# Places and collection weights of a mixture of experts as outer products, with half of the dispatch's products on GpSimd

### Which function is being tuned?

```python
top_k_probs, ei = jax.lax.top_k(pb, K)                 # K = 2 of E = 16
pos = jnp.cumsum(one_hot, axis=0) * one_hot            # place in the chosen expert
...
buf = jnp.zeros((E, cap, C), xb.dtype)                 # cap = 8
buf = buf.at[ei2.ravel(), pos.ravel()].set(xr, mode='drop')
...
h = jax.nn.silu(gg) * h                                # each expert on its places
o = jnp.einsum('enh,ehc->enc', h, w_proj)
...
out = eo_b[ei_b, pos_b]                                # collect; a place over 7 is clipped
return jnp.sum(tk_b[..., None] * out, axis=1)
```

### Which lines change?

Instead of comparing slot numbers, a token's one-hot row of 16 experts is multiplied by a one-hot row of 8 places; each product is one operation of 128x512 with both inputs broadcast. For the dispatch VectorE makes the first expert's product, GpSimd the second's, and VectorE adds them. For the collection the one-hot rows of the experts are first multiplied by the probabilities, and VectorE makes both products and adds them. The three early groups of weights are made every other turn of the experts' loop, and GpSimd's memset of the column of ones waits for all eight groups.

```diff
+        def crossed(eng, to, picked, places, n):
+            js = slice(n * TPG, (n + 1) * TPG)
+            four = [P, TPG, E0, CAP]
+            return eng.tensor_tensor(to.rearrange("p (q e s) -> p q e s", q=TPG, e=E0),
+                                     picked[:, js].unsqueeze(3).to_broadcast(four),
+                                     places[:, js].unsqueeze(2).to_broadcast(four), ALU.mult)
...
             phase_end(pool, 4)
+            for n in range(NG):
+                after(pool, "places", n - 2)
+                crossed(pool, ring[2][n % 2][:], oh2, kept2, n).then_inc(S("second_places"), 1)
             phase_end(pool, 5)
...
-            after(pool, "weights_turned", AHEAD - 1)
+            after(pool, "weights_turned", NG - 1)
             pool.memset(V[:, :, C:C + 1], 1.0).then_inc(S("ones"), 1)
...
-                own(stt(sc, i, float(CAP), rc, ALU.mult, ALU.add))
-                own(tsc(sc, sc, 100.0 * CAP, None, ALU.add))
-                own(stt(sd, sc, 1.0, rb, ALU.add, ALU.mult))
-                own(tsc(sd, sd, -1.0, None, ALU.add))
+                own(tt(place, iota8, bc(rc, CAP), ALU.is_equal))
+                own.do(tt(kept, place, bc(rb, CAP), ALU.mult))
...
+            def first_places(n, u):
+                after(dve, "dispatched", n - 2)
+                own.do(crossed(dve, ring[1][u][:], oh1, kept1, n))
+
             def places(n, u):
-                after(dve, "dispatched", n - 2)
-                for q in range(TPG):
-                    j = n * TPG + q
-                    own.do(tsc(ring[2][u][:, q * C:(q + 1) * C], iota[:], sd1[:, ds(j, 1)], None, ALU.is_equal))
+                dve.wait_ge(S("second_places"), n + 1)
                 own.sync()
-                for q in range(TPG):
-                    j = n * TPG + q
-                    cs = slice(q * C, (q + 1) * C)
-                    last = stt(ring[1][u][:, cs], iota[:], sd2[:, ds(j, 1)], ring[2][u][:, cs], ALU.is_equal, ALU.add)
-                last.then_inc(S("places"), 1)
-
-            in_order((places, 0))
+                tt(ring[1][u][:], ring[1][u][:], ring[2][u][:], ALU.add).then_inc(S("places"), 1)
+
+            in_order((first_places, 0), (places, 1))
             phase_end(dve, 5)
+
+            def weights_of(n, to, other):
+                own.do(crossed(dve, to, oh1, place1, n))
+                own(crossed(dve, other, oh2, place2, n))
+                return tt(to, to, other, ALU.add)
...
+            own.do(tt(oh1, oh1, bc(m1, E0), ALU.mult))
+            own.do(tt(oh2, oh2, bc(m2, E0), ALU.mult))
             dve.wait_ge(s_ctxk, 16)
             ctx_stats(0)
...
-                for j in range(2 * p, min(2 * p + 2, AHEAD * TPG)):
-                    cs, ws = slice(j % TPG * C, (j % TPG + 1) * C), slice(j * C, (j + 1) * C)
-                    own.do(tsc(ahead[:, ws], iota[:], sc1[:, j:j + 1], m1[:, j:j + 1], ALU.is_equal, ALU.mult))
-                    own.do(tsc(ring[2][0][:, cs], iota[:], sc2[:, j:j + 1], m2[:, j:j + 1], ALU.is_equal, ALU.mult))
-                    if j % TPG == TPG - 1:
-                        ws = slice(j // TPG * 512, (j // TPG + 1) * 512)
-                        own.sync()
-                        tt(ahead[:, ws], ahead[:, ws], ring[2][0][:], ALU.add)
+                if p % 2 and p // 2 < AHEAD:
+                    weights_of(p // 2, ahead[p // 2], ring[2][0][:])
...
-                for q in range(TPG):
-                    j = n * TPG + q
-                    cs = slice(q * C, (q + 1) * C)
-                    own.do(tsc(ring[0][u][:, cs], iota[:], sc1[:, ds(j, 1)], m1[:, ds(j, 1)], ALU.is_equal, ALU.mult))
-                    own.do(tsc(ring[1][u][:, cs], iota[:], sc2[:, ds(j, 1)], m2[:, ds(j, 1)], ALU.is_equal, ALU.mult))
-                own.sync()
-                tt(ring[0][u][:], ring[0][u][:], ring[1][u][:], ALU.add).then_inc(S("weights"), 1)
+                weights_of(n, ring[0][u][:], ring[1][u][:]).then_inc(S("weights"), 1)
```

More of the change, by code:

```diff
@@ L237, in program @@
         rt = sb("rt", [P, 12, NT])
-        (m1, m2, i1, i2, sd1, sd2, sc1, sc2, ra, rb, rc, rd) = (rt[:, i, :] for i in range(12))
+        (m1, m2, i1, i2, ra, rb, rc, rd) = (rt[:, i, :] for i in range(8))
+        place1, place2, kept1, kept2 = (R7[:, 5 * NT * E0 + i * NT * CAP:5 * NT * E0 + (i + 1) * NT * CAP]
+                                        .rearrange("p (j s) -> p j s", s=CAP) for i in range(4))
         s_ctx, s_w, s_wsq, s_l0, s_l1, s_cond, s_ctxk, s_out = (
@@ L290, in program @@
         AHEAD = 3
-        ahead = R7[:, 0:AHEAD * 512]
+        ahead = [R7[:, i * 512:(i + 1) * 512] for i in (0, 1, 4)]
+        def crossed(eng, to, picked, places, n):
[4 more added lines that the diff above has]
+                                     places[:, js].unsqueeze(2).to_broadcast(four), ALU.mult)
         COUNTED = {"NAMF": ("z_stats", "z_rstd", "z_z"), "KAMF": ("z_turned", "z_zT"),
@@ L574, in dve_rest @@
             own.do(tt(bvu[:], bank[7][:, 0:C], ROW["bu"], ALU.add))
-            for k, (oh, i, sd, sc) in enumerate(((oh1, i1, sd1, sc1), (oh2, i2, sd2, sc2))):
+            iota8 = iota[:, 0:CAP].unsqueeze(1).to_broadcast([P, NT, CAP])
+            for k, (oh, place, kept) in enumerate(((oh1, place1, kept1), (oh2, place2, kept2))):
                 ps = bank[k][:].rearrange("p (j e) -> p j e", e=E0)
@@ L1082, in turn_collect @@
                 for q in range(TPG):
-                    w = ahead[:, n * 512:(n + 1) * 512] if n < AHEAD else ring[0][u][:]
+                    w = ahead[n] if n < AHEAD else ring[0][u][:]
                     last = pe.transpose(bank[u][:, q * C:(q + 1) * C], w[:, q * C:(q + 1) * C], ident[:])
```

### Where does the old version spend its time?

How to read it: one execution, slowest core, us unless ns; L and a number is a source line. 1 busy time by engine, 2 the same in 40 slices (tenths; PEclk the granted TensorE clock), 3 DMA queues, 4 the chain that set the end, 5 groups by cost and what they waited for, 6 DMA issues and landing times.

```text
span 1170.7 us, 33469 instructions
## 1 busy us (share of the span) xinstructions
PE 959.9 (82%) x10733; PEld 760.6 (65%) x10733; DVE 779.4 (67%) x3177; ACT 588.4 (50%) x1766; POOL 497.0 (42%) x1000
## 2 busy tenths in 40 slices
PE   2789999999999979677826757567569999999998
PEld 1667777777777767433614545455358888888887
DVE  7855566555555544687799989989955555555555
ACT  5544444444444444256578888788652222222222
POOL 2299777777776213012285674856850000000000
PEclk9855555555555555588977878978759999999999
DMA  5000000000000010103100000000000000000000
GB/s 188 1 1 0 0 0 0 0 0 0 0 0 0 0 55 1 72 1 126 55 1 2 1 1 2 1 1 1 1 0 1 9 9 9 6 3 9 9 9 9
DMA packets 3878, 17.14 MB, mean 15 GB/s; under 512 B 1008, under 2 KB 1136, under 8 KB 3056
## 3 DMA queue, kind: packets, MB, share of 16 engines
q1 hardware_dynamic: 3824, 16.52, 3.7%
HBM read 14.42 MB, written 2.10 MB: 14 GB/s over the span
## 4 chain that ended last, share of the span: by engine, by line
PE 30%; DVE 14%; POOL 7%; ACT 4%; issue 3%; ACTq 0%; DVEq 0%; POOLq 0%; PEldq 0%
PE bank L1204 15%; PE bank L1197 10%; DVE bn L446 2%; DVE R L727 2%; POOL rs L459 2%; POOL rs L502 1%; DVE mv L450 1%; POOL ring L511 1%; DVE ring L715 1%; PE bank L1155 1%; DVE ring L600 1%; POOL ve L458 1%; PE bank L1168 1%; POOL nm L457 1%; PE bank L1124 1%
## 5 line engine op out<-in xcount | busy, mean ns | idle before, releaser
L970 ACT ACTIVATE ring<-bank 128x512 f32<-128x512 f32 x128 | 76.6, 598 | 216.9 <-PE bank L1204 210.5
L1204 PE MATMUL bank<-zT_high_,weights_halves 128*128 x512 | 165.6, 405 | 6.5 <-DVEq L313 3.3
L789 DVE TENSOR_TENSOR ring<-ring,bank 128x512 f32<-128x512 f32 x128 | 88.0, 687 | 69.5 <-PE bank L1204 56.8
L1686 PEld LDWEIGHTS bank<-awb,W1B 128*128 128x128 f16 x4096 | 119.0, 104 | 22.2 <-issue 21.5
L1686 PE MATMUL bank<-awb,W1B 128*128 128x4 f16 x4096 | 129.6, 167 | 0.4 <-DVE awb L1540 0.4
L1197 PEld LDWEIGHTS bank<-W1B,ring 128*128 128x128 f32 x1024 | 123.1, 192 | 4.7
L1197 PE MATMUL bank<-W1B,ring 128*128 128x128 f32 x1024 | 123.4, 275 | 0.0
L777 DVE SCALAR_TENSOR_TENSOR X<-bank,R,X 128x128 f32 x256 | 72.1, 345 | 63.8 <-PE bank L1197 63.8
L1204 PEld LDWEIGHTS bank<-zT_high_,weights_halves 128*128 128x128 f32 x512 | 93.1, 191 | 24.0 <-issue 7.2
L1204 PE MATMUL bank<-zT_low,weights_halves 128*128 x256 | 100.9, 394 | 0.0
L1625 ACT ACTIVATE h<-bank,b_h 128x32 f32<-128x32 f32 x128 | 36.8, 288 | 110.9 <-PE bank L1704 110.9
(11 more groups left out here) (374 smaller groups left out, 2337.9 us busy)
## 6 DMA issues: line engine op xcount, KB each, us to landing
X<-x_dram SPq DMA_DIRECT2D x4, 512.0 KB, 5.6
R<-ctxT_dram SPq DMA_DIRECT2D x1, 2048.0 KB, 12.4
R<-ctx_tok_dram SPq DMA_DIRECT2D x1, 2048.0 KB, 7.7
R<-condb_dram SPq DMA_DIRECT2D x1, 2048.0 KB, 7.6
W1B<-wgu_dram SPq DMA_DIRECT2D x1, 2048.0 KB, 12.1
out_dram<-X SPq DMA_DIRECT2D x8, 256.0 KB, 2.0
W1B<-wgf_dram SPq DMA_DIRECT2D x1, 1024.0 KB, 4.7
W1B<-wdn_dram SPq DMA_DIRECT2D x1, 1024.0 KB, 15.3
```

Source lines behind the costliest of these rows:

```text
L789: tt(ring[2 + f][e % 2][:], ring[f][e % 2][:], bank[2 + f][:], ALU.mult).then_inc(S("prod"), 1)
L970: act.activation(ring[f][e % 2][:], bank[f][:], ACT.Silu).then_inc(S("ffn_silu"), 1)
L1204: last = mm(ps, wgu2[w_][:, e, at:at + P], zT2[z_][:, ds(n * 512, 512)], start=(i == 0), stop=(i == 2))
L1686: last = mm(psC[g][:, 4 * p:4 * p + 4], EWp[i][:, g * (BG // 2) + p, :], awb[g][:, 2 * p:2 * p + 2, :].rearrange("p b k -> p (b k)"), star ...
```

### What were the times without the change?

| what | us |
|---|---|
| median of three runs | 1178.56 |
| profiled execution: its time, its span | 1172.38, 1170.7 |
| dispatch, 493.30 to 513.00: VectorE, TensorE, ScalarE, GpSimd busy | 15.57, 11.22, 9.94, 0 of 19.70 |
| experts, 513 to 546: VectorE, TensorE, ScalarE, GpSimd busy | 27.55, 25.82, 18.19, 10.03 of 33.00 |
| collection, 546 to 573.8: VectorE, TensorE, ScalarE, GpSimd busy | 21.44, 22.10, 18.89, 6.35 of 27.80 |
| L649, a 128x128 compare and multiply on VectorE, most often | 0.34 |
| L501, a 128x4 addition on GpSimd, most often | 0.23 |
| L493 and L511, 128x512 operations of two inputs on GpSimd, mean | 1.264, 1.268 |

### What was predicted before the run?

The prediction took VectorE to set the pace where the change acts, with GpSimd and VectorE excluding each other. Its terms, +4.4 - 3.6 - 0.35 + 0.5 = +0.95 us, gave about 1179 us, range 1171.5 to 1184.5.

### Did it help?

The kernel now needs 0.68% more time.

The changed kernel takes 1182.21 us (median of nine runs, 1180.77 to 1188.52); the kernel before took 1175.98 us in nine runs (1171.91 to 1179.41). The ratio of the means, 1184.36 to 1176.39, is 1.0068, with a 95% interval of 1.0044 to 1.0092: slower by about 0.7%. Four of the changed kernel's nine runs took 1186.57 to 1188.52 us and five 1180.77 to 1182.21; the profiled one took 1181.15, and nothing here shows what made the four longer.

A forecast was written before the change was run, and what follows sets the result against it.

The forecast's parts named there:

- an outcome that was given 0.17: Whole kernel: slower by over 0.3%, chance 0.17; within 0.3% had 0.62 and faster by over 0.3% had 0.21.
- the sum of what VectorE and GpSimd exclude each other from: Dispatch turn: two VectorE operations and GpSimd's product added, not overlapped, 2.5 us a group; overlapped on paper about 1.35 us.
- a loss of 4.4 us: Dispatch: 0.55 us more a group than before, for eight groups 4.4 us lost.
- two-input operations of the two engines exclude each other: Dispatch: VectorE and GpSimd operations block each other, as when a 0.34 us compare took 1.38 beside GpSimd's 1.26.
- The slow case: Dispatch: GpSimd's product takes twice as long with its broadcast inputs, giving about 1188 us for the kernel.
- The collection was to give back 3.6 us: Collection: weights fall from about 3 us to 2.6 to 3 a group, VectorE keeps up with TensorE, 3.6 us gained.
- The small operations ahead of the dispatch: Last step before the dispatch: it loses small operations, 0.35 us gained.
- The two extra products ahead of the experts: Start of the experts' stage: two more products, of which 0.5 us shows as a cost.

### Why was the prediction right about the range and wrong about the dispatch?

The forecast was about 1179 us, no change being the likeliest, with 1171.5 to 1184.5 as its range. The measured time, 1182.21 us, lies in the range, but the kernel is slower by 0.7% (ratio 1.0068, 1.0044 to 1.0092), an outcome that was given 0.17. That it stayed in the range is luck: the forecast was added to 1178.56 us for the kernel before, which then took 1175.98, and on the base of 1178.56 the measured ratio would have given 1186.6 us.

**Main cause.** The dispatch stage became 11.92 us longer (19.78 to 31.70 us), because VectorE's next product waits for TensorE and is issued ahead of an addition that is ready. With two buffers this makes a chain: TensorE's group, VectorE's product, its addition, TensorE's next group, 3.67 us a turn instead of 1.96. With the addition issued ahead of the product, and nothing else changed, the stage took 21.58 us and the kernel 1171.29 us, ratio 0.9978 (0.9968 to 0.9987) to the kernel before. With a third buffer and the order as it was, the stage took 21.60 us and the kernel 1171.77 us, ratio 0.9974 (0.9964 to 0.9984).

**The step that failed.** The prediction took a turn of the dispatch to be the sum of what VectorE and GpSimd exclude each other from, 0.6 + 0.6 + 1.26 = 2.5 us, and so a loss of 4.4 us. It priced the engines' work and did not follow the waits through the new order, though the diff shows it: VectorE's product for a group waits for TensorE's group two back, and is issued ahead of the addition for the group one back. The turn was 3.67 us and the loss 11.92. In that turn GpSimd's product ran while VectorE was waiting for TensorE, so that their blocking cost nothing there. With GpSimd's product moved to VectorE the stage got longer still, 34.75 us. The Trainium skill (PSUM — Partial Sum Buffer, Engine vs sequencer instructions) says that VectorE's queue is strictly first in, first out; the trace agrees, with a ready addition held up behind 2.18 us of a product's wait.

**The clock, left out of the forecast.** In both kernels TensorE had stood idle ahead of the dispatch and began its first group at a granted clock of 0.50, the lower of the two levels, 1.2 GHz. Before, it worked its first two groups on end, 4.04 us, and from about 500 us on the clock was at the upper level, 2.4 GHz (0.97 from 499.60 to 509.40). In the chain it was idle for 1.59 us of each 3.67, and the clock stayed at 0.50 until the last two groups, which came on end and in the second of which it rose. So the mean of the stage was 0.57 against 0.83 before, and a group's dispatch took 2.08 us instead of the 1.16 of the later groups before. With four more 128x128 products a group in TensorE's idle time, the stage's clock was 0.84, the dispatch of a group from the third on 1.16 us, and a turn 2.75 us. So 0.92 us of a turn is the clock's, on top of the chain.

**The blocking itself is there.** The forecast that two-input operations of the two engines exclude each other held where they meet: with the addition put first, an addition of 0.69 us showed 1.37, and turns took 2.07 to 2.50 us, above the 1.96 of the kernel before. So 2.5 us was the upper end: GpSimd's product with both inputs broadcast took 1.07 us alone, and not the 1.26 of the additions it was priced by. The slow case, in which it would take twice as long, did not occur.

**The other terms.** The collection was to give back 3.6 us and gave 3.91: TensorE now turns the weights of a group every 2.48 us, and none of them late. The prediction put this down to the products alone; GpSimd's moved memset and additions, one of which had held a compare for 1.38 us instead of 0.34, may have a part of about 1 us in it. The small operations ahead of the dispatch were to give 0.35, and that stretch is 0.61 us shorter. The two extra products ahead of the experts were to cost 0.5, and the stage is 0.14 us longer. With 11.92 in place of 4.4, the sum is 11.92 - 3.91 - 0.61 + 0.14 = 7.5 us; the profiled spans differ by 8.7, of which 1.32 was there before the changed part began.

### What carries over to other kernels?

When one stage of a pipeline is split in two on the same engine, write down the engine's queue and ask of each operation what it waits for and who stands behind it: the one whose inputs are ready goes first, or the buffers get one more. Busy times and rules on shared resources give a turn's lower bound; the waits decide whether it is reached. An engine that is left idle by such a chain may then stay at a lower clock, as TensorE did here at 0.50 for most of the stage, and lengthen the chain that idles it.

### What did the runs show of the hardware?

Work added to an idle engine can shorten a stage: 32 products of 128x128 as filler on TensorE, four behind each group, raised its granted clock from 0.57 to 0.84, and the stage took 27.86 us against 31.70 (the kernel 1177.83 us in one run). And a product of two broadcast inputs costs GpSimd 1.07 us for 128x512, less than the 1.264 to 1.268 us of its additions of that size in the kernel before; why was not tried.
